# Attention output products with the scores as weights, in four quarters of 32 columns, and a TensorE transpose of their result

**Profile.** One profiled execution on the slowest core, in us unless ns is written; L12 is line 12 of the kernel. 1 busy time (PEld: TensorE's weight loads), 2 busy tenths in 40 slices (PEclk: granted clock), 3 DMA queues, 4 the chain that ended last, 5 costly groups with the idle time before them and its releaser, 6 DMA issues. The chain is left out here.

```text
span 1003.8 us, 18239 instructions
## 1 busy us (share of the span) xinstructions
PE 866.1 (86%) x5344; PEld 698.6 (70%) x5344; DVE 801.5 (80%) x1296; ACT 617.4 (62%) x1058; POOL 306.8 (31%) x288
## 2 busy tenths in 40 slices
PE   4846699775986379999999999999999999999695
PEld 3744598564874157777777777877777777777484
DVE  4997922898545738999999999999999999998654
ACT  2523731443643557787778778777877877786373
POOL 2331000343664022333322233332233333222464
PEclk9978756995995689999999999999999999999798
DMA  5003540100001212222222222212222221220001
GB/s 204 1 0 74 90 58 1 63 0 1 1 0 42 54 62 72 82 75 81 69 79 82 70 82 75 84 67 76 85 69 83 74 82 68 79 72 33 1 0 42
DMA packets 71620, 58.53 MB, mean 58 GB/s; under 512 B 37344, under 2 KB 53472, under 8 KB 71456
## 3 DMA queue, kind: packets, MB, share of 16 engines
q1 hardware_dynamic: 71584, 58.08, 19.6%
HBM read 53.61 MB, written 4.46 MB: 58 GB/s over the span
## 5 line engine op out<-in xcount | busy, mean ns | idle before, releaser
L1641 DVE SCALAR_TENSOR_TENSOR arena<-ps,arena 128x511 f32<-128x511 f32 (+2 forms) x192 | 143.2, 746 | 27.6 <-ACT arena L1479 12.0
L1587 POOL TENSOR_TENSOR HL<-arena,HH 128x512 fp32r<-128x512 f32 x64 | 84.3, 1317 | 223.4 <-ACT HH L1471 181.8
L1605 POOL TENSOR_TENSOR arena<-arena 128x512 f32<-128x512 f32 x64 | 83.3, 1301 | 216.0 <-ACT arena L1520 216.0
L1660 DVE TENSOR_TENSOR arena<-arena 128x384 f32<-128x384 f32 (+2 forms) x192 | 127.3, 719 | 16.1 <-ACT arena L1515 16.1
L1404 PE MATMUL ps<-arena 128*128 128x256 f32 x512 | 127.4, 391 | 0.2 <-DVE arena L1691 0.2
L1649 DVE TENSOR_TENSOR arena<-arena 128x512 f32<-128x512 f32 x128 | 118.1, 923 | 0.0
L1485 ACT ACTIVATE arena<-ps 128x512 f32<-128x512 f32 x128 | 76.0, 594 | 66.5 <-PE ps L1369 65.0
L1349 PE MATMUL ps<-XH,HH 128*128 128x512 f32 x256 | 112.4, 439 | 3.6 <-POOL HL L1587 3.6
L425 PE MATMUL ps<-XH,ring 128*128 128x512 f32 x224 | 91.0, 406 | 17.5 <-DVE arena L519 14.2
L1404 PEld LDWEIGHTS ps<-arena 128*128 128x128 f32 x512 | 91.6, 188 | 19.7 <-issue 5.3
L1349 PE MATMUL ps<-XL,HH 128*128 128x512 f32 x256 | 100.7, 393 | 0.0
(11 more groups left out here) (218 smaller groups left out, 1893.8 us busy)
## 6 DMA issues: line engine op xcount, KB each, us to landing
arena<-in_w_zx SPq DMA_DIRECT2D x64, 256.0 KB, 3.2
arena<-cs_rows SPq DMA_DIRECT2D x64, 256.0 KB
arena<-in_w_out SPq DMA_DIRECT2D x64, 128.0 KB, 9.3
W<-in_w SPq DMA_DIRECT2D x1, 2304.0 KB, 10.3
arena<-in_w_gu SPq DMA_DIRECT2D x1, 1536.0 KB, 15.5
feature_rows<-arena SPq DMA_DIRECT2D x8, 192.0 KB, 2.6
arena<-feature_rows SPq DMA_DIRECT2D x24, 64.0 KB, 3.0
X<-in_x SPq DMA_DIRECT2D x1, 1024.0 KB, 5.7
```

Of the source, the lines that this page charges most:

```text
L1587: pool.tensor_tensor(WL[:, u % 2, :, :], WZX[:, u % 2, :, :], WH[:, u % 2, :, :].bitcast(fp32), ALU.subtract).then_inc(sem("m_wl"), 1)
L1605: pool.tensor_tensor(YA[:, back, :], YA[:, back, :], YQ[:, u % 2, :], ALU.add).then_inc(sem("m_ya"), 1)
L1641: dve.scalar_tensor_tensor(CV[:, u, s:SEQ], ps[:, BX, 0:SEQ - s], CVP[:, ds(t.tile(front, u), 1), TAPS - 1 - s:TAPS - s].squeeze(1), CV[:, ...
L1660: ins = dve.tensor_tensor(XW[:, u, lo:lo + n, :].rearrange("p c (h e) -> p c h e", h=2), blocks(XTK[:, u, 0:n * P]), D6[:, front, lo:lo + ...
```

**Timings so far.**

- median of 3 runs: 1005.59 us (1004.18 to 1006.24)
- the profiled execution's own time: 1005.52 us
- its span: 1003.8 us
- attention, from the first scores (`scores(0)`) to the last product of `final(1)`: 121.48 to 174.53 us
- TensorE busy in 126 to 162 us: 36.00 of 36.00 us
- granted clock of TensorE, 110 to 115 us: 1.00
- granted clock, 120 to 162 us: 0.50
- granted clock, 162 to 166 us: 0.51
- granted clock, 166 to 175 us: 1.00
- one pair's scores on TensorE (i = 2, from 144.83 us): 3.60 us
- one pair's spread of keys on VectorE (i = 3, from 150.79 us): 2.29 us
- one pair's copy of scores on VectorE (i = 2, from 148.48 us): 0.86 us
- one pair's spread of values on ScalarE (i = 3, from 150.65 us): 3.29 us
- one pair's copy of turned features on ScalarE (from 149.94 us): 0.81 us
- `final(0)` on TensorE, from 160.03 us: 6.59 us
- `final(1)` on TensorE, from 170.81 us: 3.72 us

**Reference program.**

```python
qp = _softmax_kernel(q, rand_matrix)          # sin and cos features, no softmax over tokens
kp = _softmax_kernel(k, rand_matrix)
kv = jnp.einsum('bhsf,bhsd->bsfd', kp, v)
out = jnp.einsum('bhsf,bsfd->bhsd', qp, kv)
out = out.reshape(b, s, HID)
return out @ Wo.T + bo
...
x = x + _L0_attn_ref(_layernorm(x, axis=-1), ...)
```

**Change tried.** In `outputs`, the operands change places: the scores (128 x 32) become the weights, and 128 columns of values move. The 16 products of a pair go round the four quarters of 32 PSUM partitions. The result lies with tokens and heads on the partitions, so VectorE copies it to SBUF (`keep_part`, into the new tile `OT`), TensorE turns it in four transposes into PSUM bank 5 (`turn_out`), and ScalarE's `keep_out` reads that bank. The program orders of the three engines are changed around it.

```diff
+        OT = at.take(4 * P)
...
+            def keep_part(i):
+                dve.wait_ge(sem("a_out"), i + 1)
+                if i:
+                    dve.wait_ge(sem("a_yt"), i)
+                dve.tensor_copy(OT, ps[:, 0, :]).then_inc(sem("a_ot"), 1)
...
             phases(PAIRS - 1)
             keep_scores(0)
             spread_keys(1)
+            keep_part(0)
+            spread_keys(2)
             keep_scores(1)
-            spread_keys(2)
+            keep_part(1)
+            spread_keys(3)
             keep_scores(2)
-            spread_keys(3)
+            keep_part(2)
             keep_scores(3)
+            keep_part(3)
...
             def keep_out(i):
-                act.wait_ge(sem("a_out"), i + 1)
+                act.wait_ge(sem("a_yt"), i + 1)
                 act.activation(YT[:, :, b, :, half * 2 * OCT:(half + 1) * 2 * OCT],
-                               ps[:, 0, :].rearrange("p (n k h) -> p k h n", k=2, h=NH),
+                               ps[:, 5, :].rearrange("p (n k h) -> p k h n", k=2, h=NH),
                                ACT.Copy, scale=2.0 / HD).then_inc(sem("a_yk"), 1)
...
             sines(3)
+            keep_features(1)
             spread_values(1, first)
-            keep_features(1)
+            keep_features(2)
             spread_values(1, second)
             keep_out(0)
-            keep_features(2)
             spread_values(2, first)
+            keep_features(3)
             spread_values(2, second)
             keep_out(1)
-            keep_features(3)
...
             def outputs(i):
                 pe.wait_ge(sem("a_sev"), i + 1)
                 pe.wait_ge(sem("a_vbd"), 2 * (i + 1))
                 if i:
+                    pe.wait_ge(sem("a_ot"), i)
+                for n in range(2 * OCT):
+                    q, at_ = n % 4 * 2 * NH, n // 4 * P
+                    mm = pe.matmul(ps[q:q + 2 * NH, 0, at_:at_ + P], SSZ[:, i % 2, n, :, :].rearrange("p k h -> p (k h)"),
+                                   VBS[i % 2][:, n, :], start=True, stop=True)
+                mm.then_inc(sem("a_out"), 1)
+
+            def turn_out(i):
+                pe.wait_ge(sem("a_ot"), i + 1)
+                pe.wait_ge(sem("a_ph"), PAIRS)
+                if i:
                     pe.wait_ge(sem("a_yk"), i)
-                for n in range(2 * OCT):
-                    mm = pe.matmul(ps[:, 0, n * 2 * NH:(n + 1) * 2 * NH], VBS[i % 2][:, n, :],
-                                   SSZ[:, i % 2, n, :, :].rearrange("p k h -> p (k h)"), start=True, stop=True)
-                mm.then_inc(sem("a_out"), 1)
+                for n in range(4):
+                    mm = pe.transpose(ps[:, 5, n * P:(n + 1) * P], OT[:, n * P:(n + 1) * P], ident[:, :])
+                mm.then_inc(sem("a_yt"), 1)
...
             scores(0)
             turn_features(1)
             outputs(0)
+            turn_features(2)
             scores(1)
-            turn_features(2)
+            turn_out(0)
             outputs(1)
+            turn_features(3)
             scores(2)
-            turn_features(3)
+            turn_out(1)
             outputs(2)
             scores(3)
+            turn_out(2)
             final(0)
             outputs(3)
+            turn_out(3)
             final(1)
```

**Predicted.** The prediction took attention to be bound by TensorE's own work at half clock. Some 7.5 us up to the first projection and about 1 us in the last pair summed to 8.4 us less: 997.2 us, range 991.5 to 1001.0.

**Effect.** Change in run time: -1.6%.

The changed kernel takes 989.94 us (median of 4 runs, 989.36 to 992.75); the kernel before, in the same comparison, 1005.91 us (1004.18 to 1006.96). The ratio is 0.9843, 95% interval 0.9823 to 0.9863, which is 15.8 us less (the two medians lie 15.97 us apart). The profiled execution took 989.36 us, its span is 987.6 us.

The account below looks back on a forecast made before the run.

Parts of the forecast that it names:

- Attention was bound by TensorE's own work at half clock: In attention, from 126 to 162 us, TensorE is busy without a gap at a granted clock of 0.50.
- Four quarters side by side bring a pass to about 70 ns: Output product: 70 ns a pass at half clock instead of 215, 32 passes in about 2.2 us instead of 6.87.
- The strongest way to slower: Output product: quarters don't run side by side, transposes and copy add 1.3 us in four rounds, 1011 us; slower 0.06.
- The rounds up to the first projection shrink by 7.5 us, since features land late: Attention's rounds: 10.9 us less TensorE work, but late features leave the first projection some 7.5 us earlier, at about 152.5.
- The projection of the first two pairs keeps its length: First projection in attention: no saving counted; a clock rising before it would give some us more, outside the sum.
- The last pair's chain is 1 us shorter: Last pair: product 1.1, copy 0.7, four transposes 0.5, copy 0.6 us replace product 3.65, copy 0.60; about 1 us less.
- The sum is 8.4 us: Attention as a whole: the rounds and the last pair's chain together save 8.4 us, which the barrier passes on.

**Why the prediction had the direction and missed the size.**

The main cause of the measured outcome is TensorE time freed in a stretch where TensorE was the limit. Before, it was busy 38.55 of 38.55 us between attention's first scores and its first projection, at a granted clock of 0.50, and 6.87 us of each round went into 32 passes of the output product, one after another at 215 ns each. With the small operand as weights and the passes going round four quarters of the array, the product takes 1.94 us, the new transposes 1.12 us, and the stretch 29.28 us. Leaving out 9 of the 16 products in the old form (under the new program orders) frees nearly the same TensorE time; it brought the ratio to 0.9883, where the change has 0.9843.

- **Attention was bound by TensorE's own work at half clock.** Right. The new program orders alone, with the old product, didn't shorten it (ratio 1.0003), and the kernel with 9 of 16 products left out did.
- **Four quarters side by side bring a pass to about 70 ns.** Right, in size (1.94/32 = 61 ns) and in that they run side by side. At half clock, 16 passes start in 0.85 us when they go round the quarters. With the four products of a quarter after one another, the first four passes, which have no neighbour in another quarter, fill the same 0.85 us: 213 ns each, as long as with 128 columns of weights. So the smaller load by itself shortened nothing. It did get shorter, from 333 ns in the rows with 128 columns at half clock to 177 ns with 32, but the 128 columns that now move hold the pass at 213 ns: with only 32 of them moving, the product in quarters fell from 1.94 to 0.66 us. The Trainium skill, "TensorE: Matmul & The Clock Gate", section "LDWEIGHTS (loading the stationary operand)", ties the time of a load to its columns; the trace agrees in direction, the load's duration falling less than fourfold. "TensorEngine Tiling (Array Packing)" of the Trainium skill, section "When to Use Tiling", names the swap of operands together with four column tiles for 32 moving columns; the trace agrees that the two belong together, with 213 ns for a pass of the swap without neighbours and 61 ns with them.
- **The strongest way to slower: without neighbours side by side a pass stays at 215 ns, 1011 us.** The pass time is borne out where a pass had no neighbour (213 ns). The kernel's time for that case wasn't measured. Placing the four products of a quarter after one another didn't take all neighbours away: over the whole product a pass took 77 ns at the full clock, against 34 ns going round and 114 ns in the old form. The kernel took the same 989.5 us, but its clock between the first scores and the first projection was 0.81, where the changed kernel has 0.56.
- **The rounds up to the first projection shrink by 7.5 us, since features land late.** This term was too small: 9.27 us. The features of the last pair were turned at 136.22 us, 16.9 us after the first scores, and the scores behind them started after 18.4 us, where I had 19.2; from there to the projection it took 10.9 us, where I had 11.8. Behind those waits the new orders, which I had counted as needed, brought no measurable time: with the old ones the changed kernel took 989.68 us, at a clock of 0.68 in that stretch.
- **The projection of the first two pairs keeps its length.** This was the step that failed, with the term above. I let the clock stay at 0.50 up to its end and named a rise only as an aside, outside the sum. From its start to the last product it took 4.36 us in place of 6.22, at a clock of 0.81 in place of 0.53: 1.86 us that the sum had at nothing. Not all of that need come from the change: with the old product and the new orders alone the same piece took 5.19 us, at a clock of 0.68. The stretch ahead of it was at 0.56 on average, no longer at 0.50. In three profiles with the old product and 32 columns moving the clock was exactly 0.50 from the first scores to the projection; in the three with 128 columns moving in quarters it was 0.56, 0.68 and 0.81; in the old form with 128 columns moving it was 0.73, and attention as a whole 6.27 us shorter than with 32. The quarters with only 32 columns moving stayed at 0.50 too.
- **The last pair's chain is 1 us shorter.** Nearly right: 1.32 us to the next stage.
- **The sum is 8.4 us.** Attention gave 12.6 us in the profiles: 1.8 us above the term for the rounds, 1.9 for the projection, 0.3 for the last pair's chain, and 0.2 us ahead of the first scores. The remaining 3.6 us of the difference of the two spans lie in stages that weren't changed: 2.0 ahead of attention and 1.6 behind. I had nothing in the range for them, though eight profiles scatter by 2.3 us ahead of attention and by 4.0 us behind it (828.4 to 830.0 us with the old form of the product, 826.1 to 828.7 us with quarters).

The time came out 1.6 us below the stated range of 991.5 to 1001.0, by these terms together: the projection's clock at nothing, the rounds too small, and the unchanged stages.

What stays open is the last quarter of the gain. The old form with 7 products had a ratio of 0.9883; quarters with only 32 of 128 columns moving, also at a clock of 0.50 up to the projection, had 0.9836. In their profiles 1.8 us of that lie in attention (88.41 against 86.64 us, where product and transposes together are 1.3 us shorter a round) and 1.3 us behind it, within the scatter, while the stages ahead took 0.7 us more. The old form with 7 products also waits 0.96 us for VectorE's copy of the scores ahead of each of two products, where the changed kernel turns the output. So the share of the clock in the kernel's time isn't settled, and neither is whether the stages behind attention are really shorter with the new form.

**What to carry to other kernels.**

Where a float32 product has fewer columns moving than its weights have, make the small operand the weights and let the passes go round the quarters of the array. Do both: here narrow weights alone left a pass at 213 ns, and side by side they brought it to 61 ns. Check the clock of a row before comparing it with another: a row of 3.28 us here began at half clock and ended at the full one. Price the freed TensorE time at the granted clock of that stretch, and let the sum include what the clock may do once the mix of work changes, in both directions. Before taking credit for a difference outside the changed stage, look at how much that stage scatters among profiles of unchanged code.

**What the runs showed of the hardware.**

- TensorE was busy in the rows for all of 38.55 us and its granted clock stayed at 0.50, the lower level of 1.2 GHz, until the projection with 256 columns moving had begun; it was back at 1.00 (2.4 GHz) from 166 us on. The Trainium skill, "TensorE: Matmul & The Clock Gate", Part 1, says that throttled is the default and activity releases it; here TensorE's rows without a gap for 38.55 us went by at the lower level, so for this mix of passes the measurement doesn't bear that sentence out.
- With weights of 128 columns, 128 columns moving instead of 32 left the product's length nearly as it was (1.72 against 1.65 us at the full clock) and came with a clock of 0.73 in the stretch instead of 0.50, in one profile of each.
- In one quarter of the array, passes with 32 columns of weights and 128 moving follow each other every 213 ns at half clock, as with 128 columns of weights. Going round four quarters, four start within one such time: 61 ns a pass over the whole product, and 34 ns at the full clock. With 32 columns moving it is 0.66/32 = 21 ns at half clock.
- With the passes of each quarter after one another, the first four are 213 ns apart, and over the whole product a pass still takes only 77 ns at the full clock, less than the 114 ns of the old form.
